# Attention by pairs of batches: exp in pieces or fused by half, row sums on GpSimd, v in column groups, graph layers staggered by pair

### What is the reference?

```python
h = jnp.maximum(_layernorm(x, axis=-1), 0.0)          # x: 64 batches, 128 tokens, 128 wide
x = x + _L0_gnn_ref(h, L0_gnn_W, adj)
h = jnp.maximum(_layernorm(x, axis=-1), 0.0)
x = x + _L1_gnn_ref(h, adj, ...)
return x

def _L0_gnn_ref(h, W, adj):                            # H = 4 heads of 32
    qkv = h @ W
    ...
    mask = jnp.where(adj == 0, -jnp.inf, 0.0)
    scores = jnp.einsum('bhid,bhjd->bhij', q, k) / np.sqrt(HEAD_DIM) + mask
    attn = jax.nn.softmax(scores, axis=-1)
    out = jnp.einsum('bhij,bhjd->bhid', attn, v)

def _L1_gnn_ref(x, adj, ...):
    h = jax.nn.relu(jnp.einsum('ts,bsh->bth', adj, x @ Wg0 + bg0))
    h = jax.nn.relu(jnp.einsum('ts,bsh->bth', adj, h @ Wg1 + bg1))
    for p in range(1, MAX_SKIP + 1):                   # MAX_SKIP = 4: windows of p tokens
        wins = h[:, :nw * p, :].reshape(Bv * nw, p, Hd)
        last = _lstm_last(Wih[p - 1], Whh[p - 1], bih[p - 1], bhh[p - 1], wins)
        idx = jnp.arange(nw) * p + (p - 1)
        h = h.at[:, idx, :].set(last.reshape(Bv, nw, Hd))
    return h
```

### Which lines change?

Attention now takes its halves by pairs of batches. (0, 0) and (1, 1) have exp in eight ACTIVATEs that read the scores in PSUM, with the row minimum as bias (q is scaled by a negative number, and the mask's sign is turned); (0, 1) and (1, 0) keep the subtraction on VectorE and one ACTIVATE. The row sums of three halves are made on GpSimd by halving, those of (1, 1) in the ACTIVATE's accumulator. v is the stationary operand, in groups of 32 columns, and the result is transposed back. The second norm is one ACTIVATE for each batch; scale and shift come from GpSimd. Some small work changes its engine (lower part of the second group's hT, graph and LSTM biases to GpSimd; k of group 1 and one copy of probabilities to VectorE). The graph layers of the pairs are interleaved. Tile and semaphore declarations and some removed bodies are left out; `PB` is 2.

```diff
@@ -302,28 +315,69 @@
                 g_.tensor_tensor(rstd[:, layer, g, at], veps[:, layer, g, at], minus_half[:, at], ALU.pow)\
                     .then_inc(rstd_ready[layer], 1)
 
...
+            def scale_and_shift(g, half):
+
+                n = 2 * g + half + 1
+                at = pair_at(half)
+                pool.wait_ge(var_ready[1], n)
+                g_.tensor_scalar(veps[:, 1, g, at], mv[:, 1, g, at, 1], LN_EPS, 1.0, ALU.add, ALU.mult)\
+                    .then_inc(veps_ready[1], 1)
+                g_.tensor_scalar(neg_mean[:, g, at], mv[:, 1, g, at, 0], -1.0, 1.0, ALU.mult, ALU.mult)\
+                    .then_inc(neg_mean_ready, 1)
+                rsqrt(1, g, half)
+                pool.wait_ge(neg_mean_ready, n)
+                pool.wait_ge(rstd_ready[1], n)
+                g_.tensor_tensor(shift_2[:, g, at], neg_mean[:, g, at], rstd[:, 1, g, at], ALU.mult)\
+                    .then_inc(shift_2_ready, 1)
 
...
+            pool.wait_ge(lstm_w_loaded[0], 16)
+            split_w(0)
+            pool.wait_ge(hT_ready, 2)
+            g_.tensor_tensor(hT_lo[1][:], hT[1][:], hT_hi[1][:].bitcast(F32), ALU.subtract).then_inc(hT_lo_ready, 1)
+
...
+            def sum_rows(g, half):
+
+                n = ON_GPSIMD.index((g, half)) + 1
+                pool.wait_ge(exp_ready, 2 * (2 * g + half + 1))
+                g_.tensor_tensor(sum_64[:], prob[g][:, half, :, 0:N // 2], prob[g][:, half, :, N // 2:N], ALU.add)\
+                    .then_inc(sum_64_ready, 1)
+                pool.wait_ge(sum_64_ready, n)
+                g_.tensor_tensor(sum_32[:], sum_64[:, :, 0:N // 4], sum_64[:, :, N // 4:N // 2], ALU.add)\
+                    .then_inc(sum_32_ready, 1)
+                pool.wait_ge(sum_32_ready, n)
+                g_.tensor_tensor(sum_16[g][:, half], sum_32[:, :, 0:N // 8], sum_32[:, :, N // 8:N // 4], ALU.add)\
+                    .then_inc(sum_16_ready, 1)
+            sum_rows(0, 0)
+            sum_rows(0, 1)
+            scale_and_shift(0, 0)
+            sum_rows(1, 0)
+            scale_and_shift(0, 1)
+            scale_and_shift(1, 0)
+            scale_and_shift(1, 1)
+            split_w(1)
 
@@ -366,18 +420,27 @@
                 a_.activation(hT[g][:], ps[:, PRE_T, :], ACT.Relu).then_inc(hT_ready, 1)
 
...
-            def exp(g, half):
-                act.wait_ge(shifted, 2 * g + half + 1)
-                a_.activation(half_of(prob[g], half), half_of(prob[g], half), ACT.Exp, scale=SCALE)\
-                    .then_inc(exp_ready, 1)
+                read(v_sb[g][:], ps[:, V_BANK[g], :], v_done, g + 1, v_ready)
+
+            def exp(g, half, bank):
+
+                act.wait_ge(rmin_ready, 2 * g + half + 1)
+                for c in range(bank * 2 * PB, (bank + 1) * 2 * PB):
+                    total = None if (g, half) in ON_GPSIMD else row_sum[g][:, half, c:c + 1]
+                    l = a_.activation(prob[g][:, half, c, :], pair_banks(g, half)[:, c, :], ACT.Exp,
+                                      bias=rmin[g][:, half, c:c + 1], scale=-1.0, accum_out=total)
+                l.then_inc(exp_ready, 1)
+
+            def exp_fused(g, half):
+
+                act.wait_ge(shifted, FUSED.index((g, half)) + 1)
+                a_.activation(prob[g][:, half], prob[g][:, half], ACT.Exp, scale=-1.0).then_inc(exp_ready, 2)
 
             def read_probT(g, half):
-                b = S0[g] + half * HALF
-                read(half_of(probT[g], half), ps[:, b:b + HALF, :], probT_done, 2 * g + half + 1, probT_ready)
+                read(probT[g][:, half], pair_banks(g, half), probT_done, 2 * g + half + 1, probT_ready[g][half])
+
+            def read_oT(g, half):
+                read(part(oT[g], half), oT_bank(g, half), oT_done, 2 * g + half + 1, oT_ready)
@@ -410,11 +473,21 @@
             def graph_H(g, half):
                 read(part(H_hi[g], half), linear_bank(g, half), z2_done, 2 * g + half + 1, H_hi_ready, ACT.Relu)
 
+            def normalize_2(g, half):
+
+                act.wait_ge(shift_2_ready, 2 * g + half + 1)
+                for b in pair(half):
+                    l = a_.activation(hn2[g][:, b, :], X[:, g * GB + b, :], ACT.Relu, bias=shift_2[:, g, b:b + 1],
+                                      scale=rstd[:, 1, g, b:b + 1])
+                l.then_inc(hn2_ready, 1)
+
...
             def read_q(g):
-                read(qT[g][:], ps[:, PRE_Q, :], q_done, g + 1, q_ready)
+
+                act.wait_ge(q_done, g + 1)
+                a_.activation(qT[g][:], ps[:, PRE_Q, :], ACT.Copy, scale=-SCALE).then_inc(q_ready, 1)
@@ -426,30 +499,43 @@
             read_q(0)
             read_k(0)
             read_hT(1)
+            read_q(1)
             read_v(0)
-            exp(0, 0)
-            read_q(1)
-            read_k(1)
+            exp(0, 0, 0)
+            exp(0, 0, 1)
+            exp_fused(0, 1)
+            read_probT(0, 0)
+            exp_fused(1, 0)
+            read_oT(0, 0)
+            exp(1, 1, 0)
+            exp(1, 1, 1)
+            read_oT(0, 1)
+            read_probT(1, 0)
             read_v(1)
-            exp(0, 1)
-            read_probT(0, 0)
-            read_probT(0, 1)
-            exp(1, 0)
-            exp(1, 1)
-            read_probT(1, 0)
             read_probT(1, 1)
-
-            for stage in (graph_u1, graph_h1, graph_u2, graph_H):
-                for half in range(2):
-                    stage(0, half)
+            normalize_2(0, 0)
+            read_oT(1, 0)
+            read_oT(1, 1)
+
+            graph_u1(0, 0)
+            normalize_2(0, 1)
+            graph_h1(0, 0)
+            graph_u1(0, 1)
+            graph_u2(0, 0)
+            graph_h1(0, 1)
+            normalize_2(1, 0)
+            graph_H(0, 0)
+            graph_u2(0, 1)
             graph_u1(1, 0)
-            graph_u1(1, 1)
+            graph_H(0, 1)
             graph_h1(1, 0)
-            graph_h1(1, 1)
+            normalize_2(1, 1)
             act.wait_ge(bias_ready, 1)
             gates(items[0])
+            graph_u1(1, 1)
             tanh(items[0])
             gates(items[1])
+            graph_h1(1, 1)
             graph_H(1, 0)
             tanh(items[1])
...
             def scores(g):
...
+
+                for swap in range(2):
+                    if swap:
+                        pe.wait_ge(banks_turned, g + 1)
+                    for n in range(PB):
+                        for k in range(2):
+                            for half in range(2):
+                                h = 2 * k + (half ^ swap)
+                                rows = slice(h * HD, (h + 1) * HD)
+                                at = slice((half * PB + n) * N, (half * PB + n + 1) * N)
+                                l = mm(pair_banks(g, half)[:, h * PB + n, :], qT[g][rows, at], kT[g][rows, at],
+                                       start=False, stop=swap == 1 and n == PB - 1)
+                    l.then_inc(scores_done if swap else banks_turned, 1)
+
+            def transpose_prob(g, half):
+                for bank in range(2):
+                    pe.wait_ge(exp_ready, 4 * g + 2 * half + bank + 1)
+                    for c in range(bank * 2 * PB, (bank + 1) * 2 * PB):
+                        l = nc.tensor.transpose(pair_banks(g, half)[:, c, :], prob[g][:, half, c, :], ident[:])
+                l.then_inc(probT_done, 1)
...
+            def attend(g, half):
+
+                pe.wait_ge(probT_ready[g][half], 1)
+                for n, b in enumerate(pair(half)):
                     for h in range(HEADS):
...
+                        l = mm(oT_bank(g, half)[h * HD:(h + 1) * HD, n * N:(n + 1) * N],
+                               v_sb[g][:, b * D + h * HD:b * D + (h + 1) * HD], probT[g][:, half, h * PB + n, :],
+                               start=True, stop=True)
+                l.then_inc(oT_done, 1)
+
+            def attend_back(g, half):
+
+                pe.wait_ge(oT_ready, 2 * g + half + 1)
+                for n, b in enumerate(pair(half)):
+                    l = nc.tensor.transpose(att_bank(g, half)[:, n * D:(n + 1) * D], oT[g][:, b * N:(b + 1) * N],
+                                            ident[:])
+                l.then_inc(o_done, 1)
 
             def mix_1(g, half):
 
-                pe.wait_ge(hn2_ready, g + 1)
-                pe.wait_ge(adj_r_ready[g][half], 1)
+                pe.wait_ge(hn2_ready, 2 * g + half + 1)
                 for n, b in enumerate(pair(half)):
@@ -664,53 +767,60 @@
             pe.wait_ge(adj_loaded, 16)
             mm(ps[0:ROWS, PRE_V, 0:N], ones[:], adjT, start=True, stop=True).then_inc(sums_done, 1)
             pe.wait_ge(mask_ready, 1)
-            put_mask(0, 0)
-            put_mask(0, 1)
+            for bank in range(HEADS):
+                put_mask(0, bank)
             pe.wait_ge(wqk_ready, 1)
             project(0)
             norm_T(1)
             pe.wait_ge(q_ready, 1)
             pe.wait_ge(k_ready, 1)
             scores(0)
+            project(1)
```

(166 more changed lines are left out.)

75 lines of the change are left out of this document (19 added, 56 removed).

### Where does the old version spend its time?

How to read it: one execution, slowest core, us unless ns; L and a number is a source line. 1 busy time by engine, 2 the same in 40 slices (tenths; PEclk the granted TensorE clock), 3 DMA queues, 4 the chain that set the end, 5 groups by cost and what they waited for, 6 DMA issues and landing times.

```text
span 85.8 us, 1560 instructions; the slowest of 8 cores (83.9 to 85.8 us)
## 1 busy us (share of the span) xinstructions
PE 75.3 (88%) x570; PEld 65.0 (76%) x570; DVE 56.8 (66%) x171; ACT 52.5 (61%) x135; POOL 21.6 (25%) x43
## 2 busy tenths in 40 slices
PE   2968997959987998999999999999999969999900
PEld 1313556845977998989979989999999959999800
DVE  2009984999499699992285565676566675775670
ACT  2401238249573741566797959776977758877730
POOL 6505199800000028060005050000000398200030
PEclk9999999999999999999999999999999999999995
DMA  0969993000000000000000000000000002200001
GB/s 0 160 222 273 273 243 152 8 0 4 0 0 0 0 8 0 0 0 0 0 4 0 0 0 8 0 0 0 0 0 0 8 0 92 92 0 0 0 25 37
DMA packets 1884, 3.44 MB, mean 40 GB/s; under 512 B 339, under 2 KB 1494, under 8 KB 1750
## 3 DMA queue, kind: packets, MB, share of 16 engines
q1 hardware_dynamic: 1590, 3.03, 13.1%
q10 hardware_dynamic: 288, 0.33, 1.1%
HBM read 2.84 MB, written 0.52 MB: 39 GB/s over the span
## 4 chain that ended last, share of the span: by engine, by line
PE 48%; DVE 25%; ACT 11%; DMA 6%; POOL 5%; issue 2%
PE ps L574 12%; PE ps L641 10%; DMA X<-x_in 6%; PE ps L471 4%; POOL rstd L302 3%; ACT tanh_c L399 3%; DVE stats L731 3%; PE ps L587 3%; DVE prob L786 3%; DVE rmax L784 3%; PE ps L593 3%; PE ps L588 3%; ACT prob L375 2%; PE ps L559 2%; DVE xn L755 2%; PE ps L551 2%
## 5 line engine op out<-in xcount | busy, mean ns | idle before, releaser
L574 PE MATMUL ps<-H,W_lstm 128*128 128x128 f32 (+2 forms) x116 | 18.2, 301 | 0.8 <-DVE H L846 0.8
L574 PEld LDWEIGHTS ps<-H,W_lstm 128*128 128x128 f32 x116 | 15.9, 191 | 1.5 <-DVE H L846 1.0
L641 PE MATMUL ps<-h,W_lstm 128*128 128x128 f32 (+2 forms) x96 | 15.4, 304 | 0.0
L641 PEld LDWEIGHTS ps<-h,W_lstm 128*128 128x128 f32 x96 | 13.5, 191 | 0.3
L399 ACT ACTIVATE tanh_c<-cell 128x256 f32<-128x256 f32 (+2 forms) x22 | 7.9, 357 | 6.9 <-DVE cell L838 4.2
L302 POOL TENSOR_TENSOR rstd<-veps,minus_half 128x2 f32<-128x2 f32 x8 | 5.9, 758 | 23.2 <-DVE veps L744 23.2
L393 ACT ACTIVATE gate_i<-ps,half_bias 128x256 f32<-128x256 f32 (+2 forms) x22 | 8.9, 407 | 2.4 <-PE ps L641 1.3
L393 ACT ACTIVATE gate_o<-ps,half_bias 128x256 f32<-128x256 f32 (+2 forms) x22 | 9.3, 421 | 0.0
L393 ACT ACTIVATE gate_g<-ps,bias 128x256 f32<-128x256 f32 (+2 forms) x22 | 9.0, 409 | 0.0
L653 PE MATMUL ps<-warm_bf 128*128 128x512 bf16 x20 | 6.7, 492 | 2.2 <-DVE ones L859 1.6
L339 POOL TENSOR_SCALAR prob<-H 128x128 f32<-128x128 f32 x7 | 2.3, 324 | 25.4 <-DVE H L846 25.4
(11 more groups left out here) (97 smaller groups left out, 148.2 us busy)
## 6 DMA issues: line engine op xcount, KB each, us to landing
W_lstm<-WihT_in SPq DMA_DIRECT2D x1, 1024.0 KB, 8.0
W_lstm<-WhhT_in SPq DMA_DIRECT2D x1, 768.0 KB, 10.3
out<-prob SPq DMA_DIRECT2D x2, 192.0 KB, 1.9
X<-x_in SPq DMA_DIRECT2D x1, 256.0 KB, 6.2
wqkv<-W_qkv_in ACTq DMA_DIRECT2D x1, 192.0 KB, 6.0
X<-x_in ACTq DMA_DIRECT2D x1, 128.0 KB, 5.7
X<-x_in SPq DMA_DIRECT2D x1, 128.0 KB, 5.5
adj_both<-adj_in SPq DMA_DIRECT2D x1, 128.0 KB, 5.8
```

What stands on the lines that cost most here:

```text
L574: l = mm(as_tokens(gate_sums_of(it, gate), it), W_lstm[:, 0, it.p - 1, gate * P:(gate + 1) * P], tokens(it), start=True, stop=it.first)
L641: mm(gate_sums_of(it, gate), W_lstm[:, 1, it.p - 1, gate * P:(gate + 1) * P], before(h2, it), start=False, stop=True).then_inc(gate_sums, 1)
```

### What were the times without the change?

| what | value |
|---|---|
| time, median of 3 | 87.61 us (87.38 to 87.84) |
| the profiled execution: its own time, span of its slowest core | 87.89 us, 85.8 us |
| spans of the 8 cores | 83.9 to 85.8 us |
| granted TensorE clock, mean of each core | 0.99 to 1.00 of full speed |
| busy: TensorE, VectorE, ScalarE, GpSimd | 75.3, 56.8, 52.5, 21.6 us |
| share of the chain that ended last: TensorE, VectorE, ScalarE, GpSimd | 48%, 25%, 11%, 5% |

### What did the forecast say?

The prediction took a chain of waits between engines in group 0's attention and norm as the bound, then a full TensorE. Up to the third LSTM item -2.1 + 1.1 + 1.0 gave about 0, so 87.4 us, range 86.3 to 88.7.

### What happened to the run time?

The edit cost 2.6% of the run time.

The changed kernel takes 90.13 us (median; 89.71 to 90.85) against 87.72 us before. The ratio is 1.026 (95% interval 1.019 to 1.033): slower by 2.6%, outside the predicted range. The profiled execution took 89.84 us. Medians here are over all executions, and ratios leave out an execution in which the cores of one die are over 1% longer at a lower clock, or which is over 1.5% above the fastest of its kernel (here the one of 90.85 us; without it the median is 89.84).

A forecast was written before the change was run, and what follows sets the result against it.

The forecast's parts named there:

- the likeliest sum: Whole kernel: about 0 up to the third LSTM item, same work behind it; 87.4 us, chance 0.22 for within 0.5%.
- the step that the sum did attempt: Stretch up to the third LSTM item: -2.1 + 1.1 + 1.0, about 0, so 44.8 against 44.89 before.
- first graph product one us early: Group 0's attention and norm: first graph product near 32.4 instead of 33.44, but the second pair near 33.7.
- first LSTM product 2.1 us early: Staggered graph layers: first LSTM product from 40.48 to about 38.4, counted as -2.1 us.
- from there to the third LSTM item (item 2) 2.1 us longer: TensorE: mix and linear of (1, 1) move behind the first LSTM product, 1.1 us; two holes of 0.5 us, 1.0.
- Exp in eight pieces: Attention on ScalarE: about 1.9 us where one ACTIVATE takes 1.06.
- The second pair: Sum of (1, 0) stands behind norm of (0, 0): sum to 31.8, next norm to 33.3, second pair near 33.7.
- the attention product: TensorE, v as weights in groups of 32 columns: about 0.7 us instead of 1.93; transposing back adds 0.3.
- three GpSimd sums: Row sums in GpSimd's list: about 2.7 us each, estimated from its 1.69 us for 128x512.
- norm scale: GpSimd's norm: 1.5 us with its pow of 0.7; for (0, 0) at about 27.6, the next to 33.3.
- The named way to the other side: Accumulator row sums or GpSimd sums cost 0.3 us more each, later norms a microsecond late: 88.6 us; slower by over 0.5%: 0.36.

### Why was the prediction wrong?

The change costs 2.4 us (87.72 to 90.13 us), where 87.4 us and no difference by the likeliest sum were forecast. Most of the loss comes from two effects that the forecast's sum doesn't contain: cores that fall to half the TensorE clock, and an operation of attention that now stands behind a weight load. With both undone the kernel took 87.98 us, 2.15 us less. The third part is in the step that the sum did attempt.

**TensorE's clock: 1.2 us.** In the changed kernel TensorE waits 1.4 and 0.5 us just ahead of the first graph product: the first time because the copy of an attention result stands behind the second norm in ScalarE's list, the second time while the next copy is made. Around the second wait, one to four cores of each execution go from 2.4 to 1.2 GHz, for several us. In the profiled one that cost the slowest core 1.8 us. With seven idle matmuls (bf16, 512 columns) put into these waits and nothing else changed, no core span of 32 had a low clock, against 10 of 32, and the kernel took 88.95 us: 1.2 us less. The Trainium skill (TensorE: Matmul & The Clock Gate, Part 1) says that the chip gates this clock by how busy the array has been of late. The trace agrees in part: the core that fell was busy for 3.65 of the 6 us up to 32, and had a granted clock of 0.50 in the next 6, but two others with 3.62 and 3.63 busy us kept 1.00. The prediction put the clock at nothing: it spoke of waits as time alone.

**An operation behind a load: 1.0 us.** The prediction put at nothing that the lower part of group 1's hT (attention's transposed input less its rounded part) goes from VectorE into GpSimd's list, behind the split of the LSTM weights, and so behind their 1 MB load. With this one operation put ahead of the load, on top of the filled holes, the kernel took 87.98 us: 1.0 us less. In traced executions of other kernels with GpSimd's order as changed, attention waits for it up to 2.1 us on the cores where the load lands late; behind one wait of 1.9 us the clock fell too. That such a wait on the core that ends last makes the whole 1.0 us is argued and not shown: in the traced execution of the changed kernel it is at most 0.3 us, and on a core that doesn't end last.

**The rest is in the step that the sum did attempt.** In the median of the time it is 0.3 us (87.98 against 87.72). The sum counted: first graph product one us early, first LSTM product 2.1 us early, from there to the third LSTM item (item 2) 2.1 us longer, in all 0. Measured from the first score product on core 0: 0.1 early, 0.5 early, 1.7 longer, in all 1.2 us late; with the lower part of hT ahead of the load it is 0.8. Why the time shows less than these 0.8 us was not traced. So the step that failed is the first graph product one us early, given as "near 32.4" without a sum that leads to it, and with it "the first LSTM product from 40.48 to about 38.4". Its terms:

- Exp in eight pieces: 1.9 forecast, 2.17 measured, and 2.8 for the half whose ACTIVATEs also sum, since each sum brings an instruction of its own that reads the accumulator. With a VectorE reduction in place of the accumulators the first graph product came 0.6 us earlier. By the Trainium skill (ScalarE: Activation LUTs, Rules for kernel authors), an estimate for eight ACTIVATEs of 128 elements that don't overlap is 3.3 us, from 0.3 us and 0.83 ns an element; the 2.17 us measured here decide.
- The second norm on ScalarE: 0.87 us for a pair, which the sum didn't list, in front of a copy that TensorE waited for. With that copy ahead of it the first graph product came 0.8 us earlier. With both edits, the filled holes and the lower part of hT ahead of the load it came at 17.8 us after the first score product, against 19.1 without the two and 19.6 before.
- The second pair: norm scale forecast behind the sums of (1, 0). That order was seen rightly and is the second limit. Either ScalarE edit alone brought item 2 forward by 0.46 us and no more, since then ScalarE and TensorE wait for GpSimd's scale. The sums of (1, 0) put ahead of the norm scale of (0, 0) in GpSimd's list, without the ScalarE edits, moved nothing. With all three, item 2 came 1.35 us earlier than with the two side effects undone alone, and the kernel took 86.72 us, 1.0% less than the kernel before. Both ScalarE edits with the graph layers in their old order and GpSimd's list as changed left item 2 where it was: TensorE waited 2.1 us for the scale, and the new row sum on VectorE held the last pair up by 0.3 us.

What held: the attention product takes 0.64 us where 0.7 was forecast and 1.93 before; three GpSimd sums take 2.6 us (2.7 forecast) and its norm scale 1.45 (1.5). The Trainium skill (TensorE: Matmul & The Clock Gate, Why this matters for your kernels) says that products with few output columns, put in different column groups, run concurrently, 2.38 times as fast with three; here the whole product became 3.0 times as fast (1.93 to 0.64), with four groups, but with another stationary operand and column count too, so no run shows what the groups alone give. From item 0 to item 2 the staggered order takes 6.1 us against 4.4, and undoing it brought only 0.3 us in all. The named way to the other side, accumulators and GpSimd sums at 88.6 us, points the right way but has neither of the two larger losses.

The split isn't exact. By the ratios to the kernel before, each from executions side by side, the three parts are 0.7, 1.0 and 0.6 us and not 1.2, 1.0 and 0.3. The intervals of the changed kernel and of the one with filled holes overlap a little; what tells them apart is the clock. The order matters as well: the load was moved only with the holes already filled. The 1.8 us was traced in the profiled execution only; in the others the clock is known as a mean per core.

### What carries over to other kernels?

Where a change moves work between engines, look at what each moved operation now stands behind in its new list, loads above all, and take the slowest core and not the typical one. A wait of TensorE ahead of a dense stretch can cost more than its length: count the clock as a term, and fill such a wait or move the copy that ends it. When two engines' lists end within half a microsecond of each other, relieving the first gives at most that half, relieving the second alone gives nothing, and only both together give the rest.

### What did the runs show of the hardware?

- Waits of TensorE of 1.4 and 0.5 us brought it to 1.2 GHz on some cores and not on others with the same work: in four executions on one, four, three and two of eight. With one wait of 2.1 us six of eight fell, although there were idle matmuls up to it. The kernel before has waits of 1.0 and 0.9 us, 7 us apart, and six of its 304 core spans were low. Its core 5:

```profile
19.38 1.10 PE L471 MATMUL ps<-ident,prob 128*128 128x128 f32 x8 [1.03 <-ACT prob L375]
...
26.33 1.09 PE L471 MATMUL ps<-ident,prob 128*128 128x128 f32 x8 [0.91 <-ACT prob L375]
```

- The accumulator of ScalarE costs a separate instruction: 0.35 us for each exp ACTIVATE of 128 elements and its read (2.8 us for eight), against 0.27 us without it (2.17 us for eight).
- Stages repeat within 0.05 us across all eight cores once no load and no clock is in the way (item 2 at 31.83 to 31.88 us after the first score product). So steps of a few tenths can be read from one profile, even where the spans of the eight cores differ by 1.4 us (84.7 to 86.1).
